# Moving the side work among the attention steps, and a leaky ReLU in one ScalarE activation

**Trace summary.** One profiled execution on the slowest core, in us unless ns is written; L12 is line 12 of the kernel. 1 busy time (PEld: TensorE's weight loads), 2 busy tenths in 40 slices (PEclk: granted clock), 3 DMA queues, 4 the chain that ended last, 5 costly groups with the idle time before them and its releaser, 6 DMA issues.

```text
span 576.5 us, 7811 instructions; the slowest of 8 cores (562.3 to 576.5 us)
## 1 busy us (share of the span) xinstructions
PE 497.2 (86%) x3096; PEld 250.0 (43%) x3096; DVE 362.7 (63%) x585; ACT 231.3 (40%) x407; POOL 243.2 (42%) x117
## 2 busy tenths in 40 slices
PE   3899798799999799898999989999899789775792
PEld 1565464345444335343456645554332226462330
DVE  0466748855768766686487578466459578713496
ACT  1221110034654445565234457565647421434150
POOL 5000020037859438799168329737829900000000
PEclk9987586578888799999899988999699988869797
DMA  8200081027000044000350000000000000000001
GB/s 253 92 3 3 2 183 36 1 57 163 2 1 2 1 110 110 2 0 2 86 134 0 2 1 1 1 1 0 2 0 2 0 0 38 0 38 0 0 1 73
DMA packets 10068, 20.20 MB, mean 35 GB/s; under 512 B 2288, under 2 KB 3312, under 8 KB 10032
## 3 DMA queue, kind: packets, MB, share of 16 engines
q1 hardware_dynamic: 9024, 17.65, 11.8%
q10 hardware_dynamic: 720, 1.27, 1.0%
q0 software_dynamic: 288, 0.79, 0.6%
HBM read 4.95 MB, written 2.10 MB: 12 GB/s over the span
## 4 chain that ended last, share of the span: by engine, by line
PE 59%; DVE 17%; issue 14%; ACT 4%; DMA 3%; POOL 2%; ACTq 0%; POOLq 0%; DVEq 0%
PE ps L1109 21%; PE ps L1136 11%; PE ps L1176 10%; PE ps L1157 8%; DVE mxh L721 5%; DVE u L840 4%; PE ps L1187 3%; DVE k L848 2%; PE ps L1269 1%; DMA ident<-in_ident 1%; PE ps L1281 1%; DMA ks<-lo 1%; ACT prob L969 1%; POOL acc L524 1%; DVE st L600 1%
## 5 line engine op out<-in xcount | busy, mean ns | idle before, releaser
L524 POOL TENSOR_TENSOR acc<-acc,prob 128x1024 f32<-128x1024 f32 x80 | 190.1, 2405 | 29.9 <-ACT prob L969 29.9
L721 DVE TENSOR_REDUCE mxh<-ps 128x1 f32<-128x512 f32 x256 | 161.4, 682 | 48.0 <-PE ps L1157 47.1
L969 ACT ACTIVATE prob<-ps 128x512 f32<-128x512 f32 x256 | 140.1, 595 | 126.0 <-PE ps L1136 123.7
L1136 PE MATMUL ps<-qs,ks 97*128 97x512 f32 x256 | 124.7, 499 | 7.1 <-ACT prob L969 6.6
L1157 PE MATMUL ps<-ks,qs 96*128 96x512 f32 x256 | 112.0, 459 | 9.3 <-DVE mxh L721 6.4
L520 POOL TENSOR_TENSOR acc<-prob 128x1024 f32<-128x1024 f32 x16 | 37.7, 2369 | 123.6 <-ACT prob L969 123.5
L1136 PEld LDWEIGHTS ps<-qs,ks 97*128 97x128 f32 x256 | 50.6, 202 | 84.7 <-ACT prob L969 62.9
L1176 PE MATMUL ps<-prob,vo 128*32 128x512 f32 x512 | 73.9, 652 | 0.9 <-ACT prob L969 0.9
L1157 PEld LDWEIGHTS ps<-ks,qs 96*128 96x128 f32 x256 | 55.1, 217 | 29.6 <-DVE mxh L721 17.3
L533 POOL TENSOR_TENSOR rstd<-gve,minus_half 128x2 f32<-128x2 f32 x6 | 4.2, 697 | 122.7 <-DVE gve L630 122.7
L1109 PE MATMUL ps<-xn,wqk 128*128 128x512 f32 x64 | 37.7, 731 | 0.7 <-DVE att L756 0.6
(11 more groups left out here) (145 smaller groups left out, 519.6 us busy)
## 6 DMA issues: line engine op xcount, KB each, us to landing
qs<-hi SPq DMA_DIRECT2D x28, 128.0 KB, 2.4
ks<-hi SPq DMA_DIRECT2D x28, 128.0 KB, 2.4
stream<-in_x SPq DMA_DIRECT2D x4, 512.0 KB, 9.7
out<-xn SPq DMA_DIRECT2D x4, 512.0 KB, 2.6
qs<-lo SPq DMA_DIRECT2D x14, 128.0 KB, 2.3
ks<-lo SPq DMA_DIRECT2D x14, 128.0 KB, 2.3
wqk<-in_wqk SPq DMA_DIRECT2D x1, 512.0 KB, 7.9
wkv<-in_wkv SPq DMA_DIRECT2D x1, 512.0 KB, 9.6
```

Of the source, the lines that this page charges most:

```text
L524: pool.tensor_tensor(acc[:, heads, :], acc[:, heads, :], prob[:, now, heads, :], ALU.add)\
L721: dve.tensor_reduce(mxh[:, k, e:e + 1], ps[:, max_bank(b, at), :], AX_X, ALU.max, negate=True).then_inc(max_ok.sem, 1)
L969: act.activation(prob[:, at % PROBS, h, :], ps[:, k % 2, :], ACT.Exp).then_inc(p_ok.sem, 1)
L1136: pe.matmul(ps[:, k % 2, :], ks[0:STACK + 1, (u // 2) * Q4 + h, s * P:(s + 1) * P], qs[0:STACK + 1, u, h, :], start=True, stop=True).then_ ...
```

**Starting point.**

| | before |
|---|---|
| median of 3 runs | 579.32 us (575.98 to 579.64) |
| profiled execution, its own time | 578.3 us |
| its span, slowest core (core 2) | 576.5 us |
| spans of the 8 cores | 562.3 to 576.5 us |
| mean granted TensorE clock, cores | 0.871 to 0.914 |
| TensorE matmul busy | 497.2 us (86%) |
| VectorE busy | 362.7 us (63%) |
| GpSimd busy | 243.2 us (42%) |
| ScalarE busy | 231.3 us (40%) |
| chain that ended last | TensorE 59%, VectorE 17%, issue 14%, ScalarE 4% |

**Computes.**

```python
# layer 1 (L0_conv): per channel 32 x 32 attention, 1x1 convolutions around it
Q, K, V = conv1x1(x, Wq), conv1x1(x, Wk), conv1x1(x, Wv)       # 256 -> 128 channels
y = softmax(Q K^T) V                                             # per image and channel
x = batchnorm(conv1x1(y, Wr)) + x
# layer 2 (L1_conv): 8 heads of 32, 1024 positions, full attention
q, k, v = split(w_qkv @ group_norm(x)); w = softmax(q^T k)
x = x + w_proj @ (w v)
# layer 3 (L2_conv): linear attention, context 256 x 256
k, v = split(kv_w @ (xn := group_norm(x)))
out = context(softmax_n(k), v) @ softmax_c(k)
x = xn + out_w @ gelu(group_norm(out))
# layer 4 (L3_conv): filtered leaky ReLU
x = up2(x + bias) along both axes (12 taps)
x = leaky_relu(x, 0.2) * sqrt(2)
x = down2(x) along both axes (12 taps)
```

**Modification.** Every table of the order (`FIRST`, `AHEAD`, `PERIOD`, `TAIL`) is written anew, with new banks and the waits that follow from them. The copy of attention output out of PSUM, which stood with `sum`, becomes an event of its own, `raw`. The leaky ReLU, a VectorE pass over what ScalarE had copied out of PSUM, becomes the function of that ScalarE pass.

```diff
 FIRST = (
-    ... "corr0.1", "wr0a.0", "wr0b.0", "wr1a.0", "soft0a.1", "soft0b.1", "corr1.1", "wr1b.0", "stats1a.0", "stats1b.0",
-    "soft1.1", "soft2a.1", "norm1a.0", "bias.0", "norm1b.0", "soft2b.1", "y0a.1", "av0.1", "q0a.0", "q0b.0", "y0b.1",
-    "y0t.1", "av1.1", "k0a.0", "k0b.0", "wr0a.1", "wr0b.1", "v0a.0", "v0b.0",
+    ... "l0vb.1", "wr0a.0",
+    "wr0b.0", "wr1a.0", "wr1b.0", "stats1a.0", "bias.0", "corr0.1", "stats1b.0", "norm1a.0", "soft0a.1", "norm1b.0",
+    "corr1.1", "soft1.1", "soft0b.1", "q0a.0", "q0b.0", "soft2a.1", "k0a.0", "k0b.0", "soft2b.1", "av0.1", "y0a.1",
+    "av1.1", "y0b.1",
 )
 AHEAD = {
-    1: ("wr1a.1",), 15: ("join0.0", "rowmax0.0"),
+    6: ("y0t.1",), 7: ("q1a.0",), 9: ("q1b.0", "v0a.0"), 13: ("k1a.0",), 15: ("join0.0", "v0b.0"),
+    16: ("rowmax0.0", "k1b.0"), 17: ("wr0a.1",),
 }
 PERIOD = (
     {
-        0: ("q1a.0",), 1: ("q1b.0",), 3: ("k1a.0", "k1b.0"), 5: ("v1a.0",), 8: ("v1b.0",), 11: ("join1.0",),
...
+        0: ("v1a.0",), 5: ("wr0b.1",), 8: ("stats1a.1",), 9: ("wr1a.1",), 11: ("join1.0",), 13: ("rowmax1.0",),
+        17: ("raw0.0", "wr1b.1"), 18: ("stats1b.1", "diva0.0", "sum0.0"), 19: ("norm1a.1",),
...
     {
-        51: ("wu00.0", "wu01.0"), 53: ("zt1.0", "hu00.0", "hu01.0", "hu02.0"), 55: ("hu03.0",), 56: ("hd00.0",),
-        59: ("wu10.0",), 60: ("wu11.0",), 61: ("proj0a.1",),
+        55: ("divd1.1", "z1a.0"), 56: ("zt0.0",), 57: ("z1b.0", "diva2.1", "divb2.1"), 59: ("wu00.0", "zt1.0"),
+        61: ("divc2.1", "wu01.0", "hu00.0"), 62: ("hu01.0", "divd2.1", "hu02.0", "proj0a.1", "wu10.0"),
     },
 )
 TAIL = (
-    "sum3.1", "diva3.1", "divb3.1", "divc3.1", "divd3.1", "hu10.0", "hd01.0", "proj1a.1", "proj0b.1", "proj1b.1",
...
+    "proj1a.1", "diva3.1", "divb3.1", "divc3.1", "divd3.1", "sum3.1", "raw3.1", "hu03.0", "hd00.0", "hd01.0",
+    "proj0b.1", "wu11.0", "stats2a.1", "hu10.0", "proj1b.1", "stats2b.1", "hu11.0", "hu12.0", "norm2a.1", "hu13.0",
...
 )
@@ VectorE
-            def leaky(i, ct, q):
-                tall = u2[i][:, q // 2, q % 2, :, :].rearrange("p a n -> p (a n)")
-                dve.wait_ge(u2_raw.sem, u2_raw(i, 4 * ct + q + 1))
-                dve.scalar_tensor_tensor(out=tall, in0=tall, scalar=SLOPE, in1=tall, op0=ALU.mult,
-                                         op1=ALU.max).then_inc(u2_ok.sem, 1)
@@ ScalarE
                 act.activation(u2[i][:, q // 2, q % 2, :, :].rearrange("p a n -> p (a n)"), both(bank),
-                               ACT.Copy).then_inc(u2_raw.sem, 1)
+                               ACT.Prelu, alpha=SLOPE).then_inc(u2_ok.sem, 1)
...
-                if name.startswith("sum"):
+                if name.startswith("raw"):
                     unit_out(i, digit)
```

More of the change, by code:

```diff
@@ L377, in chain_kernel @@
         hu_mm = signal("hu_mm", 8)
-        u2_raw = signal("u2_raw", 8)
         u2_ok = signal("u2_ok", 8)
@@ L932, in side @@
                     wide_turned(i, int(name[2]), digit, bank)
-                elif name.startswith("hu"):
-                    leaky(i, int(name[2]), digit)
                 elif name.startswith("hd"):
@@ L1192, in _ @@
             BANK_FREED = {
-                "l0qa.1": [(l0_sb, 0, 1)], "l0qb.1": [(l0_sb, 0, 2)], "av0.0": [(l0_sb, 0, 3)],
-                "l0ka.1": [(l0_sb, 0, 4)], "av1.0": [(l0_sb, 0, 5)], "l0kb.1": [(l0_sb, 0, 6)],
-                "l0va.1": [(sub0, 0, 1)], "l0vb.1": [(sub0, 0, 2)], "corr0.1": [(l0_sb, 1, 1)],
-                "wr0a.0": [(l0_sb, 1, 2)], "wr0b.0": [(y0_ok, 0, 1)], "wr1a.0": [(l0_sb, 1, 3)],
-                "corr1.1": [(y0_ok, 0, 2)], "wr1b.0": [(l0_sb, 1, 4)], "norm1a.0": [(l0_sb, 1, 5)],
@@ L1198, in _ @@
-                "bias.0": [(l0_sb, 1, 6)], "av0.1": [(gn_v[0], 0, 6)], "q0a.0": [(bias_ok, 0, 1)],
-                "q0b.0": [(y0_ok, 1, 1)], "av1.1": [(lo1_ok, 0, 1)], "k0a.0": [(lo1_ok, 0, 2)],
-                "k0b.0": [(y0_ok, 1, 2)], "wr0a.1": [(lo1_ok, 0, 3)], "wr0b.1": [(lo1_ok, 0, 4)],
-                "v0a.0": [(res0, 1, 1)], "v0b.0": [(res0, 1, 2)], "wr1a.1": [(v1_ok, 0, 1)],
-                "rowmax0.0": [(v1_ok, 0, 2)], "q1a.0": [(res0, 1, 3)], "q1b.0": [(row_ok, 0, 1)],
-                "k1a.0": [(lo1_ok, 0, 5)], "k1b.0": [(lo1_ok, 0, 6)], "v1a.0": [(lo1_ok, 0, 7)],
@@ L1204, in _ @@
-                "v1b.0": [(lo1_ok, 0, 8)], "rowmax1.0": [(v1_ok, 0, 3)], "sum0.0": [(v1_ok, 0, 4)],
-                "wr1b.1": [(row_ok, 0, 2)], "norm1a.1": [(att_ok, 0, 1)], "rowmax2.0": [(res0, 1, 4)],
-                "q0a.1": [(gn_v[0], 1, 6)], "q0b.1": [(row_ok, 0, 3)], "sum1.0": [(lo1_ok, 1, 1)],
-                "k0a.1": [(lo1_ok, 1, 2)], "k0b.1": [(att_ok, 0, 2)], "v0a.1": [(lo1_ok, 1, 3)],
-                "v0b.1": [(lo1_ok, 1, 4)], "rowmax3.0": [(v1_ok, 1, 1)], "sum2.0": [(v1_ok, 1, 2)],
@@ L1209, in _ @@
-                "rowmax0.1": [(row_ok, 0, 4)], "q1a.1": [(att_ok, 0, 3)], "sum3.0": [(row_ok, 1, 1)],
-                "q1b.1": [(lo1_ok, 1, 5)], "proj0a.0": [(att_ok, 0, 4)], "k1a.1": [(lo1_ok, 1, 6)],
-                "k1b.1": [(x2_ok, 0, 1)], "proj1a.0": [(lo1_ok, 1, 7)], "proj0b.0": [(lo1_ok, 1, 8)],
-                "proj1b.0": [(x2_ok, 0, 2)], "v1a.1": [(x2_ok, 0, 3)], "norm2a.0": [(x2_ok, 0, 4)],
-                "v1b.1": [(v1_ok, 1, 3)], "kk0.0": [(gn_v[1], 0, 5)], "kk1.0": [(v1_ok, 1, 4)],
@@ L1214, in _ @@
-                "kk2.0": [(k_ok, 0, 1)], "rowmax1.1": [(k_ok, 0, 2)], "kk3.0": [(k_ok, 0, 3)],
-                "vv0.0": [(row_ok, 1, 2)], "vv1.0": [(k_ok, 0, 4)], "vv2.0": [(v_ok, 0, 1)], "sum0.1": [(v_ok, 0, 2)],
-                "vv3.0": [(v_ok, 0, 3)], "kmaxT.0": [(v_ok, 0, 4)], "kmaxS.0": [(att_ok, 1, 1)],
-                "ctx0a.0": [(cmc_ok, 0, 1)], "ctx1a.0": [(ksub, 0, 2)], "rowmax2.1": [(ctx_ok, 0, 1)],
-                "qT0a.0": [(ctx_ok, 0, 2)], "qT0b.0": [(row_ok, 1, 3)], "qT1a.0": [(qc_ok, 0, 1)],
@@ L1219, in _ @@
-                "qT1b.0": [(qc_ok, 0, 2)], "sum1.1": [(qc_ok, 0, 3)], "o20a.0": [(qc_ok, 0, 4)],
-                "o20b.0": [(att_ok, 1, 2)], "o21a.0": [(o2_ok, 0, 1)], "o21b.0": [(o2_ok, 0, 2)],
-                "norm3a.0": [(o2_ok, 0, 3)], "rowmax3.1": [(o2_ok, 0, 4)], "z0a.0": [(gn_v[2], 0, 5)],
-                "z0b.0": [(max_ok, 1, 128)], "z1b.0": [(row_ok, 1, 4)], "wu00.0": [(zs_ok, 0, 3)],
-                "wu01.0": [(att_ok, 1, 3)], "hu00.0": [(u1_ok, 0, 1)], "hu01.0": [(u1_ok, 0, 2)],
@@ L1224, in _ @@
-                "hu02.0": [(u2_raw, 0, 1)], "hu03.0": [(u2_raw, 0, 2)], "hd00.0": [(u2_raw, 0, 3)],
-                "wu10.0": [(u2_raw, 0, 4)], "wu11.0": [(d1_ok, 0, 2)], "proj0a.1": [(zs_ok, 0, 4)],
-                "sum3.1": [(u1_ok, 0, 3)], "hu10.0": [(u1_ok, 0, 4)], "hd01.0": [(x2_ok, 1, 1)],
-                "proj1a.1": [(p_ok, 1, 127)], "proj0b.1": [(p_ok, 1, 128)], "proj1b.1": [(raw_ok, 1, 4)],
-                "hu11.0": [(u2_raw, 0, 5)], "hu12.0": [(d1_ok, 0, 4)], "norm2a.1": [(att_ok, 1, 4)],
@@ L1229, in _ @@
-                "wd0.0": [(x2_ok, 1, 3)], "hd10.0": [(u2_raw, 0, 6)], "hu13.0": [(u2_raw, 0, 7)],
-                "kk0.1": [(x2_ok, 1, 4)], "kk1.1": [(gn_v[1], 1, 5)], "kk2.1": [(o3_ok, 0, 1)],
-                "vv0.1": [(u2_raw, 0, 8)], "vv2.1": [(d1_ok, 0, 6)], "hd11.0": [(k_ok, 1, 2)],
-                "kmaxT.1": [(k_ok, 1, 3)], "kmaxS.1": [(k_ok, 1, 4)], "wd1.0": [(v_ok, 1, 2)],
-                "ctx0a.1": [(v_ok, 1, 3)], "ctx1a.1": [(v_ok, 1, 4)], "qT0a.1": [(d1_ok, 0, 8)],
-                "qT1a.1": [(cmc_ok, 1, 1)], "qT1b.1": [(ksub, 1, 2)], "o20a.1": [(o3_ok, 0, 2)],
@@ L1235, in _ @@
-                "o21a.1": [(ctx_ok, 1, 1)], "o21b.1": [(ctx_ok, 1, 2)], "norm3a.1": [(qc_ok, 1, 1)],
-                "z0a.1": [(qc_ok, 1, 2)], "z0b.1": [(qc_ok, 1, 3)], "z1a.1": [(qc_ok, 1, 4)],
-                "z1b.1": [(o2_ok, 1, 1)], "wu00.1": [(o2_ok, 1, 4)], "wu01.1": [(zs_ok, 1, 1)],
-                "hu00.1": [(zs_ok, 1, 3)], "hu01.1": [(zs_ok, 1, 4)], "hu02.1": [(u1_ok, 1, 1)],
-                "hu03.1": [(u1_ok, 1, 2)], "wu10.1": [(u2_raw, 1, 1)], "wu11.1": [(u2_raw, 1, 2)],
-                "hd00.1": [(u2_raw, 1, 3)], "hd01.1": [(u2_raw, 1, 4)], "hu10.1": [(u1_ok, 1, 3)],
@@ L1241, in _ @@
-                "hu11.1": [(u1_ok, 1, 4)], "hu12.1": [(u2_raw, 1, 5)], "hu13.1": [(d1_ok, 1, 2)],
-                "wd0.1": [(u2_raw, 1, 6)], "hd10.1": [(u2_raw, 1, 7)], "hd11.1": [(d1_ok, 1, 4)],
-                "wd1.1": [(u2_raw, 1, 8)],
+                "corr1.0": [(l0_sb, 0, 1)], "l0qb.1": [(l0_sb, 0, 2)], "l0ka.1": [(l0_sb, 0, 3)],
+                "av0.0": [(l0_sb, 0, 4)], "av1.0": [(l0_sb, 0, 5)], "l0kb.1": [(l0_sb, 0, 6)],
+                "l0va.1": [(l0_sb, 1, 1)], "l0vb.1": [(sub0, 0, 1)], "wr0a.0": [(sub0, 0, 2)],
@@ new lines, in _ @@
+                "wr0b.0": [(l0_sb, 1, 2)], "wr1a.0": [(l0_sb, 1, 3)], "wr1b.0": [(y0_ok, 0, 1)],
+                "bias.0": [(y0_ok, 0, 2)], "corr0.1": [(l0_sb, 1, 4)], "norm1a.0": [(l0_sb, 1, 5)],
+                "corr1.1": [(l0_sb, 1, 6)], "q0a.0": [(gn_v[0], 0, 6)], "q0b.0": [(sub0, 1, 2)],
```

(44 more changed lines are left out.)

**Outcome.** New time over old: 0.8996, so faster.

The kernel after takes 519.51 us (median of 4 runs, 519.35 to 522.54), the kernel before 577.98 us (4 runs, 575.98 to 579.64). The ratio is 0.8996, with a 95% interval of 0.8939 to 0.9052: 10% faster, 58 us. The forecast of 565 us (553 to 577) had the direction and missed the size by 45 us. Some executions of every kernel run some per cent slower, with cores of a die at a lower granted clock; the ratios leave these out, the medians do not.

What follows compares the result with a forecast made beforehand. The prediction took TensorE to bound the attention and VectorE the first maxima. Its terms, 6 + 7 - 3 + 6 = 16 us off with 2 us given back for a lower clock, made 565 us, between 553 and 577.

Steps and rivals of the forecast that it cites:

- That TensorE sets the pace of the attention and VectorE that of the first maxima: TensorE bounds the attention, busy 38.87 of 40 us from 110 to 150 us; VectorE bounds 90 to 110 us, 19.34 of 20.
- The start, 6 us off and 3 back on: Before the first maxima, TensorE blocks of about 1.93 us leave the chain, 6 us off; low parts among the maxima add 3.
- The four products moved ahead, 7 us off: Image 0's q1a, q1b, k1a, k1b move from attention into the first maxima: about 9 us less, 2 more for wr products.
- The leaky ReLU, 6 us off at the end: In the tail, two VectorE blocks on the chain (4.01 and 4.44 us) vanish into the ScalarE copy; 6 of 8.5 us counted.
- The new order of the second image and the tail: Work slipping from the attention steps to the tail (hu03.0, hd00.0, wu11.0) was called neutral, with no us counted.
- The clock, 2 us back on: Denser TensorE work lowers its granted clock, giving back 2 us of the gain.
- The way to the other side: Denser first 110 us carry clock 0.56 or 0.75 into attention, TensorE waits for shared banks: 587 us; slower by over 1%: 0.06.

**Why the prediction was right in direction and wrong in size.**

**Main cause of the result.** The kernel fell from 578.0 to 519.5 us mostly because, from the second image's attention on, TensorE is no longer held up by side work on VectorE and ScalarE, and so no longer falls to half its clock behind such waits. With the first image and the start left in the old order, the new order for the second image's attention and the tail, together with the leaky ReLU on ScalarE, took 537.5 us: 38 us less than before by the ratio, and 41 by the medians. In the second image's attention TensorE's idle time went from 14.4 us to 6.5 in that run and 4.4 in the kernel after, and the time at a granted clock of 0.5 from 13.7 us to none; in the tail, idle from 34.3 to 18.4 us and half clock from 36.0 to 13.3. The rest (14.5 us in the stages' medians) comes from the new front, the order ahead of the attention and in the first image's. Some 6 of the 58 us are probably not the change: four cores of the profiled execution of before ran at a granted clock of 0.8125 for much of the first image's attention, and none of after did.

**That TensorE sets the pace of the attention and VectorE that of the first maxima** held: TensorE is busy 157.6 of 162 us in the second image's attention after.

**The start, 6 us off and 3 back on: measured nothing.** The forecast took three blocks of TensorE work out from ahead of the last key copy, and that copy came 5.8 us earlier (at 72.1 for 77.9 us, medians of the cores). But the first product for the maxima started only 3.5 us earlier (83.6 for 87.1 us): the transfers between the two took 11.5 us for 9.2, a step that the forecast left as it was. Why they took longer stays open; on core 0 ScalarE's queue took 7.1 us for 5.6 to issue its six. The first 32 maxima on VectorE then took 3.1 us longer (22.7 for 19.6), the 3 us that the forecast put back on. That number is partly luck: beside low parts of 0.66 us each it holds a transpose of 2.07 us (`y0t.1`) that the forecast did not count.

**The four products moved ahead, 7 us off: about right for what it counted, and half of what the new front brought.** Going from the run with only the late part reordered to the full change took 7.8 us off the first image's attention and 7.1 off the second's. In both together, TensorE spent 9.5 us less on the query and key products (3.7 and 5.8 us) and 1.5 us more on image 1's `wr` products, 8 us for the forecast's 7. The gain shows in both images, since three products of image 1 (`q1a`, `q1b`, `k1a`) move into the first image's stretch. The forecast gave nothing for the rest. With the old front the attention opened with 2.5 to 5.4 us at half clock, with the new one at full clock, and the logits took 2.0 us less for the same count; TensorE's idle time in the second image's attention fell by 2.1 us (6.5 to 4.4). The total time at half clock in the first image's attention hardly changed (12.0 to 10.2 us), as after has it behind a wait of 9.4 us. On the cores of before at the two usual levels, the first image's attention alone fell by 7 us, the very number of the forecast; that is luck, as it holds the faster opening and leaves out the second image's share.

**The leaky ReLU, 6 us off at the end: mechanism right, too small.** Alone in the old order it gave 563.5 us, 12 us off by the ratio: 9.2 in the tail and 3.7 in the second image's attention. The forecast counted the chain's two blocks and discounted them to 6 us. TensorE's idle time in the tail did fall by 5.5 us, but its time at half clock fell too, from 36.0 to 27.7 us, and the forecast gave nothing for that. It also gave nothing for the four passes inside the attention; the longest of them took 3.4 us in before's trace, against a median of 1.2 for all sixteen.

**The new order of the second image and the tail: put at zero, worth the most (26 us).** This is the step that failed. The forecast counted which work moved between stretches, took side work inside a stretch as neutral, and called what slipped into the tail (`hu03`, `hd00`, `wu11`) neutral as well. With the leaky ReLU already on ScalarE, the new order took that attention from 184.0 to 168.8 us: 6.6 us less idle, 10.2 us less at half clock (an estimated 4 to 5 us), and about 3 us for the work that slipped (some 1.1 us of TensorE for each of three blocks). The waits were short ones: 2.71 us for attention exponentials queued behind four of layer 3's on ScalarE, 2.60 us for maxima queued on VectorE behind a norm factor from GpSimd. The tail lost 10.9 us more (109.6 to 98.7), although it holds more work.

**The clock, 2 us back on: the wrong sign.** The forecast feared that denser TensorE work would lower it. The median clock per die rose from 0.895 to about 0.946, and the time at 0.5 fell from 97.5 to 54.2 us (sums of the stage medians). A run with TensorE alone made to wait four times in the second image's attention of the kernel after shows the direction of cause and the price. The four waits put 9.2 us of idle time into a stretch at full clock and brought 10.2 us of half clock with them, and the stretch grew by 13.4 us. Between its cores, 10.3 us more at half clock with the same idle time cost 4.3 us, 0.42 us per us. At that price the 43 us are an estimated 18 us, about a third of the gain. It is an upper bound, as the price was measured where TensorE sets the pace: in the start the half-clock time fell by 4.3 us and the stretch by nothing.

**The two parts are not additive.** The leaky ReLU put back on VectorE in the new order took 555.7 us and so cost 27 us (on the cores at the two usual levels of the clock) to 35 us (by the ratios), against 12 us in the old. The new order places it among GpSimd's additions and ahead of `divd2.1`; a pass of 1.2 us then takes up to 7.2 us, and TensorE waits 6.6 us behind it. By the Trainium skill, "SBUF — State Buffer", section "Who interferes with whom", a VectorE instruction with two inputs in SBUF contends with a GpSimd one that reads SBUF; this pass reads the same tile as both inputs, and the trace agrees. A pass with one tensor as input is stretched as well: a normalization pass of 0.8 us takes 10.4 us beside such a row of additions in the kernel after, and TensorE waits 9.4 us behind it. Without the ScalarE form, 22 of the 58 us are left.

**The way to the other side** (587 us through a low clock carried into the attention and waits for shared banks) did not come. It was the old front that carried a low clock into the attention (2.8 to 5.8 us at 0.5 on the eight cores of before), and after opens at 1.00 on all of them. In the second image's attention of core 7 the longest wait left is 1.4 us, for a ScalarE result.

**What to carry to other kernels.**

Where one in-order engine sets the pace, price a new order by the waits it removes from that engine, not by the work it moves: list its waits of 1 to 3 us in each stretch, and add what the granted clock does behind each. Side work that waits for a third engine (a norm factor, a row maximum) belongs where the paced engine's supply does not queue behind it. When a reorder comes with a cheaper form of one operation, test each without the other: here the operation alone gave 12 us, the order alone 22 us, and both 58. And look for side passes on VectorE whose duration jumps (0.8 to 10.4 us here) beside a row of GpSimd instructions: the kernel after still has one.

**What the runs showed of the hardware that was not expected.**

- In the second image's attention of before, each core has three TensorE waits of 2.46 to 2.73 us inside dense work. At 17 of these 24 the granted clock fell to 0.5, in the wait or right behind it, for 3.4 to 10.2 us. The kernel after, whose longest wait there is 1.43 us, has no time at 0.5 in that stretch on any core. The length of a wait does not decide it alone: in the first image's attention of core 1 of before the clock fell behind a wait of 1.37 us and not behind one of 1.70 us, and of the 32 waits put in by hand (1.57 to 3.33 us) 18 brought a drop, one of 1.57 us among them and two of 3.11 and 3.21 us not. With that same program the eight cores had from 3.4 to 17.1 us at 0.5.
- A VectorE pass over one SBUF tile as both inputs, 1.2 us by itself, took up to 7.2 us beside a row of GpSimd additions (11.64 us for five). A pass with one SBUF tensor as input, 0.8 us by itself, took 10.4 us beside such a row (11.56 us for five) on all eight cores of the kernel after.
- In some profiled executions pairs of cores show a third level of the clock, 0.8125, in the first 240 us or in the tail. Cores 2 to 5 of before had it and took 155.0 to 158.6 us for the first image's attention (mean clock 0.82 to 0.87), the other four 147.8 to 151.3 (0.95 to 0.96); the profiled execution of after had it on no core. What sets it is open. It puts some 6 us on before's slowest core; the medians over cores contain little of it outside the first image's attention of before.
- ScalarE's pass with the leaky ReLU takes as long as the plain copy did (1,023 against 1,022 ns).
